# Second deformable stage: two turns of the next block's offsets ahead of image 1's convolution on TensorE

### What is the reference?

```python
def _deform_dw(x, off_w, off_b, w, k, pad, dil):
    offsets = _conv2d(x, off_w, off_b, pad, dil)      # 2 * k * k channels
    ...                                               # py, px = grid + offsets
    y0 = jnp.floor(py); x0 = jnp.floor(px)
    ...                                               # 4 corners, bilinear weights
    val = corner(y0i, x0i, ...) + corner(y0i, x0i + 1, ...) + corner(y0i + 1, x0i, ...) + corner(y0i + 1, x0i + 1, ...)
    return jnp.einsum('bckhw,ck->bchw', val, w.reshape(C, K))

a0 = _deform_dw(a0, cvs_off_w, cvs_off_b, cvs_w, 5, 6, 3)   # 25 taps
a1 = _deform_dw(a1, cs_off_w, cs_off_b, cs_w, 7, 9, 3)      # 49 taps
...
return x * jnp.concatenate([conv1x1(a0), conv1x1(a1)], axis=1)
```

### What does the change do?

In the body of TensorE's program, where a next block exists, the turns of its tiles 0 and 1 are issued right after its convolution, ahead of image 1's convolution. The turns of tiles 2 and 3 stay in the loop over q. The function is shared with the first deformable stage, where no image 1 convolution follows and the two turns come ahead of the loop's first wait. Every instruction and every wait is kept.

```diff
@@ -507,10 +507,12 @@
             def body(i, last_round):
                 if not last_round:
                     convolve(i + 1, next_order(i))
+                    for q in range(2):
+                        turn(4 * next_order(i) + q, q)
                 if last_stage:
                     convolve(NB + i, late_order(i, last_round))
                 for q in range(4):
-                    if not last_round:
+                    if not last_round and q >= 2:
                         turn(4 * next_order(i) + q, q)
                     if last_stage and q == 3:
                         turn(4 * late_order(i, last_round), 0)
```

### What did one profiled run look like?

The page is one execution under the profiler, slowest core; times in us unless marked ns, Lnnn a source line. Parts: engine busy times, 40 slices in busy tenths (PEclk is TensorE's granted clock), DMA queues, the critical chain, the costliest instruction groups (busy, mean ns, idle before and its releaser), DMA issues. The chain is left out here.

```text
span 17618.3 us, 328700 instructions
## 1 busy us (share of the span) xinstructions
PE 12220.7 (69%) x123156; PEld 8685.8 (49%) x123156; DVE 10622.6 (60%) x18618; ACT 5078.2 (29%) x9372; POOL 7620.4 (43%) x7580
## 2 busy tenths in 40 slices
PE   2323231544444417998889888887899999999987
PEld 1000000311111103777777777775488888888866
DVE  3666666466666652778788778776244444444444
ACT  0000000000000001444444444443255555555542
POOL 3777777577777751555555555553000000000000
PEclk8666665766667758999999999998899999999999
DMA  5334333433333332233333333332200000000000
GB/s 150 103 103 123 103 103 103 115 98 99 99 99 100 100 101 91 77 81 81 80 81 81 80 80 82 82 80 84 70 3 3 3 3 3 3 3 3 3 29 23
DMA packets 654345, 1238.62 MB, mean 70 GB/s; under 512 B 334002, under 2 KB 373810, under 8 KB 649196
## 3 DMA queue, kind: packets, MB, share of 16 engines
q0 software_dynamic: 360960, 994.30, 20.4%
q1 hardware_dynamic: 244480, 206.85, 3.9%
q10 hardware_dynamic: 47488, 17.32, 0.4%
HBM read 1135.97 MB, written 117.63 MB: 71 GB/s over the span
## 5 line engine op out<-in xcount | busy, mean ns | idle before, releaser
L1427 DVE TENSOR_REDUCE at_ntop<-at_p_s 128x1 f32<-128x1024 f32 x2060 | 2522.0, 1224 | 2919.1 <-PE at_p_s L1233 2808.5
L1247 PE MATMUL at_p_mix<-at_mixw,at_prob 128*128 128x128 f32 x32768 | 4143.3, 280 | 0.0
L1247 PEld LDWEIGHTS at_p_mix<-at_mixw,at_prob 128*128 128x128 f32 x32768 | 4001.2, 195 | 248.0 <-issue 18.8
L1376 ACT ACTIVATE at_att<-at_p_mix 128x512 f32<-128x512 f32 x4096 | 2413.5, 597 | 3950.1 <-PE at_p_mix L1247 3949.3
L1191 POOL DMA_INDIRECT at_G<-tab_b,at_idx x2368 | 2594.4, 1096 | 721.8 <-issue 721.8
L453 POOL DMA_INDIRECT db_G<-tab_b,db_idx x2368 | 2405.5, 1016 | 946.9 <-issue 888.9
L1233 PE MATMUL at_p_s<-at_ksb,at_qt_h 128*128 128x512 f16 x8240 | 2184.3, 389 | 571.5 <-ACT at_prob L1365 509.5
L1365 ACT ACTIVATE at_prob<-at_p_s,at_bias 128x1024 f32<-128x1024 f32 x2060 | 2288.0, 1111 | 981.1 <-DVE at_bias L1428 980.6
L453 POOL DMA_INDIRECT da_G<-tab_a,da_idx x2176 | 2193.9, 1008 | 705.0 <-issue 663.6
L1273 PEld LDWEIGHTS at_p_net<-at_att,at_vsb 128*64 128x64 f32 x65536 | 2012.5, 140 | 321.9 <-issue 321.8
L1273 PE MATMUL at_p_net<-at_att,at_vsb 128*64 128x64 f32 x65536 | 2118.0, 225 | 0.0
(11 more groups left out here) (245 smaller groups left out, 12552.9 us busy)
## 6 DMA issues: line engine op xcount, KB each, us to landing
at_tapw<-in_l_tap_b POOLq DMA_DIRECT2D x320, 160.0 KB
db_G<-tab_b,db_idx POOLq DMA_INDIRECT x2368, 2.8
at_G<-tab_b,at_idx POOLq DMA_INDIRECT x2368
da_G<-tab_a,da_idx POOLq DMA_INDIRECT x2176, 2.8
at_tapw<-in_l_tap_b POOLq DMA_DIRECT2D x192, 128.0 KB
tab_b<-fimg SPq DMA_DIRECT2D x16, 1089.0 KB
xh<-gn_xout SPq DMA_DIRECT2D x8, 2048.0 KB, 6.3
v<-qkv_vs SPq DMA_DIRECT2D x16, 1024.0 KB, 4.6
```

Of the source, the lines that this page charges most:

```text
L1247: last = nc.tensor.matmul(p_mix[:, m % MIXB, t, :], prob[:, j % 2, keys:keys + PT], mixw[:, j % 2, keys // CH, :, :].rearrange("p h q -> p ...
L1376: nc.scalar.activation(att[:, j, m * MB:(m + 1) * MB, :, :].rearrange("p t h q -> p (t h q)"), p_mix[:, m % MIXB, :, :].rearrange("p t k - ...
L1427: step.link(nc.vector.tensor_reduce(ntop[:, parity, c:c + 1], p_s[:, c % 2, :], AX.X, ALU.max, negate=True))
```

### What were the times without the change?

| | before |
|---|---|
| median of 3 runs | 17617.2 us (17608.32 to 17621.34) |
| profiled execution | 17619.92 us, span 17618.3 us |
| TensorE clock granted, mean | 0.852 of full speed |
| PE / DVE / ACT / POOL busy in the span | 12220.7 / 10622.6 / 5078.2 / 7620.4 us |
| POOL, gathers of the db stage (line 453) | 2405.5 us busy, 2368 gathers, 1016 ns each |
| DVE, weighting of the db stage's patches (line 619) | 675.8 us busy, 288 instructions |

### What was expected?

The prediction took GpSimd's gathers to pace the second deformable (db) stage. From 17617 us it took off 168 us for the vanished stops and added 7 us for slowed gathers: 17,456 us, range 17,435 to 17,490.

### Faster or slower?

Change in run time: -1.2%.

The changed kernel takes 17396.5 us (four runs, 17375.3 to 17404.1) against 17617.2 us (17608.3 to 17621.3). The ratio is 0.9878, 95% interval 0.9865 to 0.9890. The profiled executions took 17404.14 and 17619.92 us, 215.8 us apart. The kernel is faster by 1.2%: the forecast had the direction, but the lower end of its range, 17,435 us, lies 39 us above the measured time.

A forecast was written before the change was run, and what follows sets the result against it.

The forecast's parts named there:

- GpSimd's stops behind it: Second deformable (db) stage: VectorE's waits sum to 735.6 us, but only GpSimd's seven stops count; they vanish, -168 us.
- VectorE's wait would be 4 us in a steady block and some 20 in the first: Db stage, VectorE waiting for the early turns: about 4 us per steady block, some 20 us in the first.
- the first deformable stage hardly moves: First deformable stage: it has no late convolution, so its time hardly moves; no size given.
- work of VectorE moved out of the stops: Db stage: VectorE work from the stops now runs beside gathers, slowing them by about 1 us a block, +7 us.
- The strongest way to the other side: Before image 1's convolution: ScalarE or TensorE waits, late prepares slip 25 us in eight blocks, 17,660 us; slower by over 0.2%: 0.02.

### Why was the prediction right in direction and 60 us short?

The kernel went from 17617.2 to 17396.5 us. The main cause is that GpSimd, whose gathers pace the second deformable stage, no longer runs out of group buffers behind VectorE's wait for the turned offsets: its idle time between gathers fell from 888.9 to 721.0 us, 167.9 of the stage's 212.7 us. The other 44.3 us are shorter gathers, 2405.5 us before and 2361.2 after. With image 1's convolution cut to one tap and the old order kept, idle time, gathers and stage (3218.9 us) were those of the changed kernel; with 86 us of other matmuls put ahead of the turns in the new order, the stage was 3438.3 us, about as long as before (3431.8).

- The prediction said that the gain is not VectorE's wait for the turns, only GpSimd's stops behind it: right. VectorE's wait fell by 591 us (735.6 to 144.3), the idle time by 167.9 us, where 168 were forecast.
- It said that VectorE's wait would be 4 us in a steady block and some 20 in the first: right, 3.84 us in the block shown and 22.8 us.
- It said that the first deformable stage hardly moves: right. Its gathers' busy time is 2193.9 us before and 2193.1 after, their idle time 663.6 and 663.4. Up to the second stage the profiled execution was 2.8 us shorter, which no experiment separates from scatter.
- It said that work of VectorE moved out of the stops would run beside gathers and slow them by about 1 us a block, 7 us in all: this step failed, in sign and in size, and no row stood behind the 1 us. The gathers' busy time fell by 44.3 us. The step looked at how much of VectorE's work runs beside gathers; what counts is at which moment a gather starts against VectorE's instructions with two SBUF inputs. A gather that starts 0.05 to 0.23 us into the first sum of corner pairs ends 0.82 us behind that sum and takes 1.94 us instead of 0.95. While VectorE catches up back to back, four of the nine groups of a tile hold a gather so; where it waits for a group to land, none does. The old wait of 88 us made it catch up for two more tiles in each block. With the two sums and the tap product left out, both orders had 2245 us of gathers, 0.1 us apart; with 50 matmuls holding the turns back by 43 us and a single stop of 12.6 us, the gathers still took 30.7 us more than in the changed kernel.
- The sum with the measured term is 17617.2 - 167.9 - 44.3 = 17405 us, beside 17404.1 us for the profiled execution. The median lies 8 us lower still, within the four runs' spread of 29 us.
- The strongest way to the other side, that the early turns would leave an engine waiting in front of image 1's convolution and make the kernel slower, did not come: that convolution started 0.6 us behind them.

The page "SBUF — State Buffer" of the Trainium skill says in "Who interferes with whom" that a VectorE instruction with two SBUF inputs contends with a GpSimd instruction that reads SBUF, and in its "Summary: rules for kernel authors" that the second one to issue blocks until the first is done. This trace agrees for the indirect gather, whose index lies in SBUF, where the sum came first: 1.94 us beside the sum of two SBUF operands, no hold beside the weighting, whose second operand lies in PSUM, nor beside the reduction. Where the gather came first, the trace shows no hold of the sum: in the changed kernel the 128x1024 sums that began while a gather ran took 1.23 us, as the others did.

### What carries over to other kernels?

An engine's wait is worth only what it makes the pacing engine stop; read that engine's own gaps, and a queue that runs a tile ahead hides most of a wait on the critical-looking engine. Then look at what follows the wait: an engine that catches up back to back can fall into step with another and hold it round after round, which shows as a second peak in the durations of one instruction and not as idle time. Put small work that another engine waits for ahead of long work that nobody waits for; here the first of two turns brought nearly all of the gain (17408.6 us with it alone).

### What did the runs show that was not expected?

The hold depends on a tenth of a microsecond in the two engines' phase. The first sum of corner pairs, two operands in SBUF, takes 1.23 us; a gather that starts 0.11 us into it loses about 1 us, and one that starts 0.07 us ahead of it nothing. Over all profiles with the sums in place, the gathers that started up to 0.03 us into the sum took 0.95 us, and every one that started between 0.05 us into it and 0.13 us ahead of its end ended 0.81 to 0.83 us behind it, so that one starting 0.78 us in took 1.27 us.

The part of the kernel behind the second deformable stage, edited in no run, took from 11069.6 to 11137.3 us. The longest were those with changed TensorE work, the short convolution (11137.3) and the added matmuls (11097.1 and 11096.6), but the changed kernel without the sums had 11093.1 too. In the run with the short convolution, 62 of the 64 us lie in the layer whose tiles the profile names at_ (10298.1 us against 10236.2), at the same mean granted clock, 0.958 of full speed, and with as much time in its gathers (2593.4 and 2594.4 us). The cause stays open. With up to 64 us it is larger than the 44 us studied here, so the total alone would have misled; the comparison needs the stage.
